# First half of an attention step: another order, other PSUM banks, and queries and keys split apart

**Profiler page.** The page is one execution under the profiler, slowest core; times in us unless marked ns, Lnnn a source line. Parts: engine busy times, 40 slices in busy tenths (PEclk is TensorE's granted clock), DMA queues, the critical chain, the costliest instruction groups (busy, mean ns, idle before and its releaser), DMA issues.

```text
span 865.0 us, 17548 instructions
## 1 busy us (share of the span) xinstructions
PE 761.1 (88%) x6744; PEld 615.5 (71%) x6744; DVE 577.9 (67%) x1051; ACT 397.5 (46%) x779; POOL 386.9 (45%) x619
## 2 busy tenths in 40 slices
PE   2489999947799999999999999998799999999994
PEld 2378888836566777776677777665478888888894
DVE  6958988943677776777877777775256555665642
ACT  5624444424256655555665555554443233333330
POOL 3458999976265543445554444543432012222200
PEclk9699999967699999999999999999799999999998
DMA  7322222103333222223332222330000000000000
GB/s 257 117 61 63 73 63 60 38 1 107 96 91 89 76 64 85 59 83 91 90 85 68 72 79 63 91 91 2 2 1 26 25 18 8 25 25 25 25 25 25
DMA packets 49267, 52.91 MB, mean 61 GB/s; under 512 B 6040, under 2 KB 46752, under 8 KB 49184
## 3 DMA queue, kind: packets, MB, share of 16 engines
q1 hardware_dynamic: 48368, 51.35, 20.2%
q10 hardware_dynamic: 816, 0.44, 0.2%
HBM read 17.78 MB, written 5.24 MB: 27 GB/s over the span
## 4 chain that ended last, share of the span: by engine, by line
PE 65%; POOL 13%; DVE 11%; issue 6%; ACT 2%; DMA 1%; DVEq 0%; SPq 0%; POOLq 0%; ACTq 0%
PE psum L109 12%; PE psum L111 11%; PE psum L110 11%; PE psum L1268 3%; PE psum L1258 3%; PE psum L1257 3%; PE psum L1223 3%; PE psum L1128 3%; POOL y_lo L714 2%; POOL zg L705 2%; POOL xtb L701 2%; PE psum L1218 2%; PE psum L1146 2%; DVE ff_g_hi L1503 2%; PE psum L1209 2%
## 5 line engine op out<-in xcount | busy, mean ns | idle before, releaser
L1358 POOL TENSOR_SCALAR_AFFINE_SELECT prob<-prob 128x256 f32<-128x256 f32 x256 | 129.6, 527 | 133.2 <-ACT prob L925 131.1
L925 ACT ACTIVATE prob<-psum 128x448 f32<-128x448 f32 x256 | 118.3, 550 | 29.5 <-PE psum L1258 29.4
L1477 ACT ACTIVATE ff_g<-psum,b_gelu 128x512 f32<-128x512 f32 x72 | 49.7, 690 | 130.2 <-PE psum L111 129.0
L1503 DVE TENSOR_SCALAR ff_g_hi<-ff_g 128x512 fp32r<-128x512 f32 x72 | 44.4, 617 | 79.1 <-ACT ff_g L1477 79.1
L1045 DVE TENSOR_REDUCE nmax<-psum 128x4 f32<-128x1024 f32 x64 | 78.1, 1221 | 18.1 <-PE psum L1223 18.0
L109 PE MATMUL psum<-w_dn_hi,ff_g_hi 128*128 128x256 f32 x288 | 81.5, 283 | 8.4 <-DVE ff_g_lo L1505 8.4
L110 PE MATMUL psum<-w_dn_lo,ff_g_hi 128*128 128x256 f32 x288 | 80.4, 279 | 0.0
L111 PE MATMUL psum<-w_dn_hi,ff_g_lo 128*128 128x256 f32 x288 | 80.2, 279 | 0.0
L1443 POOL TENSOR_SCALAR ff_ve<-ff_mv 128x4 f32<-128x4 f32 x9 | 2.5, 281 | 151.8 <-DVE ff_mv L1409 151.7
L1258 PE MATMUL psum<-q_st,k_st 99*128 99x288 bf16 x256 | 65.7, 288 | 0.0
L109 PEld LDWEIGHTS psum<-w_dn_hi,ff_g_hi 128*128 128x128 f32 x288 | 54.2, 188 | 15.1 <-DVE ff_g_lo L1505 12.3
(11 more groups left out here) (225 smaller groups left out, 2230.1 us busy)
## 6 DMA issues: line engine op xcount, KB each, us to landing
q_st<-parts SPq DMA_DIRECT2D x96, 144.0 KB, 2.6
k_st<-parts SPq DMA_DIRECT2D x96, 144.0 KB, 2.6
x_raw<-in_x SPq DMA_DIRECT2D x16, 256.0 KB, 2.6
xt_raw<-in_xt SPq DMA_DIRECT2D x16, 256.0 KB, 2.7
out_h<-ff_out SPq DMA_DIRECT2D x16, 256.0 KB, 2.3
v_rep<-v_txt_dram SPq DMA_DIRECT2D x16, 128.0 KB
fold_up<-in_w_exp SPq DMA_DIRECT2D x1, 1028.0 KB, 10.1
fold_dn<-in_w_con SPq DMA_DIRECT2D x1, 1024.0 KB, 5.6
```

Source lines behind the costliest of these rows:

```text
L925: act.activation(prob[:, i % HSLOTS], k.psum[:, SCORE_BANKS[i % 3], 0:W_KT1 + S], ACT.Exp).then_inc(s["exp_done"], 1)
L1358: pool.affine_select(out=v, in_=v, compare_op=ALU.is_ge, fill=0.0, base=0, pattern=[[0, 2], [1, P]], channel_multiplier=-1).then_inc(s["se ...
L1477: act.activation(g[:, c % 2], k.psum[:, UB[c % 2]], ACT.Gelu, bias=k.b_gelu[:, c:c + 1]).then_inc(s["g_ready"], 1)
L1503: dve.tensor_scalar(g_hi[:, c % 2], g[:, c % 2], 1.0, None, ALU.mult).then_inc(s["g_hi"], 1)
```

**Starting point.**

| | before |
|---|---|
| median of 3 runs | 862.91 us (861.87 to 865.98) |
| profiled execution, its own time | 866.74 us |
| span in the profile | 865.0 us |
| busy PE / DVE / ACT / POOL | 761.1 / 577.9 / 397.5 / 386.9 us |
| share of PE in the chain that ended last | 65% |
| granted TensorE clock, mean | 0.951 |
| 165 to 600 us: PE / DVE / ACT / POOL busy | 391.18 / 302.20 / 231.38 / 216.71 us of 435 |

**Task.**

```python
h = token_mixing(x)                          # 16 x 256 x 256
h = jnp.concatenate([h, txt], axis=1)        # 16 x 288 x 256
def attn(x, Wq, bq, Wk, bk, Wv, bv, Wo, bo):
    q, k, v = (split_heads(x @ W + b) for W, b in ...)
    scores = einsum('bhqd,bhkd->bhqk', q, k) / sqrt(16)
    scores = where(causal, scores, -10000.0)
    probs = softmax(scores, axis=-1)
    return einsum('bhqk,bhkd->bhqd', probs, v) ... @ Wo + bo
h = h + attn(layernorm(h), ...)
h = h + ffn(layernorm(h), ...)
```

**Patch.** TensorE's first half of a step goes from "input, maxima, context, values, queries, normalised context, keys, output" to "input, context, maxima, queries, keys, normalised context, values, output". Keys move from banks 4 and 5 to 2 and 3, the normalised context's transposition from 2 and 3 to 4 and 5, the output from 2 (text rows 3) to 7 (text rows 3), the text block of transposed scores from 7 to 6. ScalarE no longer makes float32 copies of queries and keys (`qk`): it writes the highest bfloat16 part from PSUM, and VectorE takes the remainder from PSUM with one instruction per bank; queries and keys are done apart. The factor of the queries is put into their weights, once, by GpSimd. The store of the maxima's rows goes from ScalarE's queue to SyncE's, and the last weighing of values comes before the last block of scores for the maxima.

```diff
@@ prepare, gpsimd
         pool.wait_ge(att_in, 64)
+        pool.tensor_scalar(raw_att[:, 0], raw_att[:, 0], HD ** -0.5, 0.0, ALU.mult, ALU.add).then_inc(q_scaled, 1)
+        pool.wait_ge(q_scaled, 1)
@@ attend
-    qk = sb("qk", [P, 2, 2, S])
+    rest = sb("rest", [P, 2, 2, S])
+    Q_BANKS, K_BANKS, CTX_BANKS, OUT_BANK, OUT_TXT_BANK = (0, 1), (2, 3), (4, 5), 7, 3
@@ sync, step
+            if b := turn.batch(3):
+                sp.wait_ge(s["mT_ready"], b.n + 1)
+                sp.dma_start(q_st[b.stack][SR:SR + NPARTS], mrow[:]).then_inc(mrow_loaded[b.stack], 16)
...
-                for r, ready in enumerate(("part_h", "part_m", "parts_ready")):
-                    sp.wait_ge(s[ready], b.n + 1)
...
+                for x, r in ((0, 0), (0, 1), (1, 0), (0, 2), (1, 1), (1, 2)):
+                    sp.wait_ge(s[("part_h", "part_m", "parts_ready")[r]], b.n * 2 + (x + 1))
...
@@ scalar
-        def leave_qk(b):
...
-                for a in range(2):
-                    last = act.activation(qk[:, x, a], k.psum[:, base + a, 0:S], ACT.Identity,
-                                          bias=k.b_qk[:, x, a:a + 1], scale=scale)
...
-            act.activation(parts[:, 0].rearrange("p x q -> p (x q)"), qk[:].rearrange("p x a q -> p (x a q)"),
-                           ACT.Copy).then_inc(s["part_h"], 1)
+        def leave_high(b, x):
+
+            act.wait_ge(s[("q_ps", "k_ps")[x]], b.n + 1)
+            if x == 0:
+                if starts(b):
+                    guard_mix(act)
+                else:
+                    all_stacked(act, Batch(b.n - 1))
+            for a, ps in enumerate((Q_BANKS, K_BANKS)[x]):
+                last = act.activation(parts[:, 0, x, S * a:S * a + S], k.psum[:, ps, 0:S], ACT.Identity,
+                                      bias=k.b_qk[:, x, a:a + 1])
+            last.then_inc(s["part_h"], 1)
...
         def step(turn):
-            if (b := turn.batch(1)) and not starts(b):
-                round_xt(act, b)
-            if b := turn.batch(3):
-                move_maxima(b)
+            if own_b := turn.batch(1):
+                if not starts(own_b):
+                    round_xt(act, own_b)
+                leave_high(own_b, 0)
+                leave_high(own_b, 1)
...
-            if b := turn.batch(1):
-                leave_qk(b)
@@ vector
-        def split3(b, half):
...
+        def leave_rest(b, x):
+
+            dve.wait_ge(s["part_h"], b.n * 2 + (x + 1))
+            wait_since(dve, s["parts_ready"], (b.n - 1) * 2 + (x + 1))
+            for a, ps in enumerate((Q_BANKS, K_BANKS)[x]):
+                last = dve.scalar_tensor_tensor(out=rest[:, x, a], in0=k.psum[:, ps, 0:S], scalar=k.b_qk[:, x, a:a + 1],
+                                                in1=parts[:, 0, x, S * a:S * a + S], op0=ALU.add, op1=ALU.subtract)
+            last.then_inc(s["rest_h"], 1)
+
+        def split_middle(b, x):
+            dve.wait_ge(s["rest_h"], b.n * 2 + (x + 1))
+            dve.tensor_copy(parts[:, 1, x], rest[:, x].rearrange("p a q -> p (a q)")).then_inc(s["part_m"], 1)
+
+        def split_low(b, x):
+            dve.wait_ge(s["part_m"], b.n * 2 + (x + 1))
+            dve.tensor_tensor(parts[:, 2, x], rest[:, x].rearrange("p a q -> p (a q)"), parts[:, 1, x],
+                              ALU.subtract).then_inc(s["parts_ready"], 1)
...
+            if own_b and not starts(own_b):
+                rest_xt(dve, own_b)
             if probs_b:
                 leave_mrow(probs_b)
-            if own_b and not starts(own_b):
-                rest_xt(dve, own_b)
...
             if out_b:
                 normalise_ctx(out_b)
+            if own_b:
+                leave_rest(own_b, 0)
+                split_middle(own_b, 0)
+                leave_rest(own_b, 1)
+            if out_b:
                 rest_ct(out_b)
...
+            if own_b:
+                split_low(own_b, 0)
             if (next_b := turn.batch(0)) and not starts(next_b):
                 stats(dve, next_b)
             if out_b:
                 add_residual(out_b)
...
                     maxima(max_b, g)
-                if g < 2 and own_b:
-                    split3(own_b, g)
+                if own_b and g < 2:
+                    (split_middle, split_low)[g](own_b, 1)
@@ tensor, turn_ctxn
-            pe.wait_ge(s["mt_max"], min(b.n + 2, BATCH) * GROUPS)
@@ tensor, project_qk, keys
-                wait_since(pe, s["ctxn_ready"], (b.n - 2) * 3)
+                wait_since(pe, s["mt_max"], (b.n - 1) * GROUPS)
+                wait_since(pe, s["mT_ready"], b.n - 1)
@@ tensor, scores_for_max
-                    pe.wait_ge(s["qk_ready"], min(b.n + 2, BATCH))
+                    pe.wait_ge(s["rest_h"], 2 * min(b.n + 2, BATCH))
@@ tensor, scores_transposed
                 if h == 2:
-                    pe.wait_ge(s["expt_done"], b.n + 1)
+                    wait_since(pe, k.h_done, b.n)
@@ tensor, step
             if own_b:
                 turn_xn(own_b)
+            if out_b:
+                turn_ctx(out_b)
             if probs_b:
                 turn_maxima(probs_b)
-            if out_b:
-                turn_ctx(out_b)
-            if max_b:
-                project_v(max_b)
             if own_b:
                 project_qk(own_b, 0)
-            if out_b:
-                turn_ctxn(out_b)
...
                 project_qk(own_b, 1)
...
+            if out_b:
+                turn_ctxn(out_b)
...
+            if max_b:
+                project_v(max_b)
             if out_b:
                 project_out(out_b)
@@
-ORDER = "s0 m0 s1 m1 m2 s2 m3 s3 v0 m4 m5 s4 m6 s5 v1 m7 s6 m8 s7 m9 v2 m10 m11 v3".split()
+ORDER = "s0 m0 s1 m1 m2 s2 m3 s3 v0 m4 m5 s4 m6 s5 v1 m7 s6 m8 s7 m9 v2 m10 v3 m11".split()
```

More of the change, by code:

```diff
@@ L245, in prepare @@
         sem(x) for x in ("up_turned", "up_hi", "up_lo", "dn_hi", "dn_lo"))
-    act_done = sem("prep_act_done")
+    act_done, q_scaled = sem("prep_act_done"), sem("q_scaled")
     steps = []
@@ L763, in attend @@
     ct_lo = sb("ct_lo", [P, 2, 3 * LT + S], F32R)
-    names = ("txt_put v_txt_ps v_txt_out v_txt_stored v_rep_in v_rep_put b_wide b_ps b_out xn_ready xnT_ps xnT_hi xnT_lo q_ps k_ps v_ps qk_ready part_h rest_h part_m rest_m "
+    names = ("txt_put v_txt_ps v_txt_out v_txt_stored v_rep_in v_rep_put b_wide b_ps b_out xn_ready xnT_ps xnT_hi xnT_lo q_ps k_ps v_ps part_h rest_h part_m rest_m "
              "parts_ready v_ready m0_ps m1_ps mt_ps m0_max m1_max mt_max mp_h mr_h mp_m mr_m mp_ready mT_ps mT_ready "
@@ L880, in step @@
                 wait_since(sp, s["st_ps"], (b.n + 1 - STACKS) * NH)
-                for r, ready in enumerate(("part_h", "part_m", "parts_ready")):
-                    sp.wait_ge(s[ready], b.n + 1)
[L883 to L887, removed]
+                for x, r in ((0, 0), (0, 1), (1, 0), (0, 2), (1, 1), (1, 2)):
+                    sp.wait_ge(s[("part_h", "part_m", "parts_ready")[r]], b.n * 2 + (x + 1))
+                    stack, slots = ((q_st[u], SLOTS_Q), (k_st[u], SLOTS_K))[x]
+                    for i, of in enumerate(slots):
+                        if of == r:
+                            sp.dma_start(stack[i:SR:len(slots)].rearrange("d (a t) q -> d a (t q)", t=2),
+                                         parts[:, r, x]).then_inc(stack_loaded[u], 16)
@@ L912, in round_ct @@
             wait_since(act, s["o_ps"], b.n)
-            act.activation(own_columns(ct_hi, b), k.psum[:, 2:4, 0:S], ACT.Copy).then_inc(s["ctxT_hi"], 1)
+            act.activation(own_columns(ct_hi, b), k.psum[:, 4:6, 0:S], ACT.Copy).then_inc(s["ctxT_hi"], 1)
         def exps(b, g):
@@ L918, in exps @@
                 wait_since(act, s["ctx_ps"], b.n * GROUPS)
-                act.activation(prob_txt[:].rearrange("p g q -> p (g q)"), k.psum[:, 7, 0:GROUPS * LT],
+                act.activation(prob_txt[:].rearrange("p g q -> p (g q)"), k.psum[:, 6, 0:GROUPS * LT],
                                ACT.Exp).then_inc(s["expt_done"], 1)
@@ L936, in leave_v @@
                            ACT.Copy).then_inc(s["v_ready"], 1)
-        def move_maxima(b):
-            act.wait_ge(s["mT_ready"], b.n + 1)
-            act.dma_start(q_st[b.stack][SR:SR + NPARTS], mrow[:]).then_inc(mrow_loaded[b.stack], 16)
         def step(turn):
-            if (b := turn.batch(1)) and not starts(b):
-                round_xt(act, b)
-            if b := turn.batch(3):
-                move_maxima(b)
+            if own_b := turn.batch(1):
[3 more added lines that the diff above has]
+                leave_high(own_b, 1)
             if turn.is_step(1):
@@ L1010, in rest_ct @@
             wait_since(dve, s["o_ps"], b.n)
-            dve.tensor_tensor(own_columns(ct_lo, b), k.psum[:, 2:4, 0:S], own_columns(ct_hi, b).bitcast(F32),
+            dve.tensor_tensor(own_columns(ct_lo, b), k.psum[:, 4:6, 0:S], own_columns(ct_hi, b).bitcast(F32),
                               ALU.subtract).then_inc(s["ctxT_lo"], 1)
-        def split3(b, half):
[L1016 to L1026, removed]
```

(58 more changed lines are left out.)

**Effect.** The kernel needs nearly the same time, 0.35% less.

| | before | after |
|---|---|---|
| median of 20 runs each | 862.91 us (860.44 to 865.98) | 859.31 us (858.32 to 862.64) |
| ratio to before | | 0.9965, 95% interval 0.9957 to 0.9973 |
| profiled execution, its own time / span | 866.74 / 865.0 us | 860.61 / 858.9 us |

By the medians the change gains 3.6 us; the ratio of the runs puts it at 0.35%. The two profiled executions differ by 6.1 us: that of before was 3.8 us above the median of its kernel, that of after 1.3 us. Differences between the two traces are read with that in mind.

What follows compares the result with a forecast made beforehand. TensorE was taken to set the pace in the attention stage, at 24.83 us a step. Savings of 0.5 + 0.3 us over 16 steps, less 1 us of preparation, took 862.9 to 851 us, range 842 to 860.

Steps and rivals of the forecast that it cites:

- the swap fills the gap of 0.81 us before the maxima: Attention step, TensorE: twelve context transpositions (1.53 us) run ahead of the maxima's and cover a hole of 0.81 us.
- 0.5 us of the 0.81 remain: Attention step: maxima split about 0.3 us later, rounded input may cost 0.2 to 0.3 us; 0.5 us gain kept.
- nothing is gained in the wait before the output projection: TensorE's 0.18 us wait for ct_lo: rest of context behind four PSUM reads and a cast on VectorE; no gain counted.
- ScalarE's lighter copying brings 0.3 us in the second half: Before the exponentials: half of ScalarE's copying goes, and TensorE's 0.29 us wait on the first exponentials with it.
- the splits on VectorE between the maxima cost TensorE nothing: VectorE loses splits of 1.35, 0.75 and 1.59 us between the maxima, but TensorE didn't wait for them.
- 0.8 us a step, times 16, less 1 us for the preparation: Whole kernel: 0.5 + 0.3 us a step gives 13 us, less 1 us for GpSimd's added scaling; 12 us gained.
- the other side of the forecast: ScalarE and VectorE order, or bank 7, holds TensorE 1.2 us a step: gain gone, about 869 us; slower given 0.08.

**Why the prediction was wrong: one swap was the gain, and the rest of the change took most of it back.**

**The main cause.** The change is two things. The swap on TensorE (transposing the context ahead of the maxima), done alone in the kernel before, gives 848.63 us, 14.4 us less than before, and takes TensorE's waits for the split maxima from 15.2 to 0.7 us. All the rest of the change without the swap gives 875.7 us, 12.3 us more than before. Together they gave 859.31 us: a gain of 3.6 us. The forecast was 851 us, with 842 to 860 as the range and 12 us as the gain; the time lies inside the range, but the gain is under a third of what was forecast.

**That the swap fills the gap of 0.81 us before the maxima: right.** TensorE's waits there fell from 15.2 to 0.9 us in the whole change.

**That 0.5 us of the 0.81 remain, as the later tail of the list delays the maxima and the rounded input: the mechanism was right, and 0.39 us were measured** for the first half of a step (10.45 to 10.06 us). With the old tail put back (the last scores for the maxima ahead of the last weighing of values) the whole step fell from 24.25 to 23.98 us and the time to 857.13 us. So this loss was a choice of the change, not a price of the swap: with the swap alone the step gained all of 0.85 us.

**That nothing is gained in the wait before the output projection: right.** It even cost a little: TensorE's weight loads there waited for ct_lo, the rest of the rounded context, 3.3 us in ten full steps, against 1.8 us before. The reads of PSUM ahead of it on VectorE took 0.51 us each, where 0.4 was reckoned.

**That ScalarE's lighter copying brings 0.3 us in the second half: right in sign, 0.19 us measured** (14.38 to 14.19 us). The first exponential began 0.66 us after the first scores instead of 0.84. That the splits on VectorE between the maxima cost TensorE nothing fits: with the swap alone they stayed there, and the second half took 14.38 us as before while the step gained its 0.85 us in the first half.

**That this makes 0.8 us a step, times 16, less 1 us for the preparation: this step failed.** An ordinary step gained 0.58 us, and one that also projects a text tile 0.30 us or, the last time, 0.01. Nor are there sixteen of them: by the traces, from the start of the fourth batch to that of the last there are eight ordinary steps, three with a text tile, and the first full one, which gained 2.3 us; together 7.55 us, and 2.8 us more came behind them. And the sum had no term for the filling of the pipeline but the 1 us of preparation. By the two traces the change lost 4.25 us up to the start of the fourth batch, and the preparation took only 0.65 us of that, as far as the start of the first input's transposition shows (181.61 to 182.26 us). These traces make a gain of 6.1 us; the medians make 3.6, and the profiled execution before was 3.8 us above its median.

**What the filling lost to.** It lost to the order on VectorE, as far as the runs show it. The statistics of the second batch moved behind queries and keys, 2.28 us later. The cast of the queries, moved forward, met GpSimd as it set rows of ones in the stacked keys, and took 3.16 us instead of 0.46; TensorE stood for 2.75 us. Behind that wait its granted clock was 0.50 of full speed, 1.2 GHz, from 222 to 238 us, where the same product of scores took 0.63 us instead of 0.39, so part of the loss was paid at the lower clock; how much was not tried apart. With the statistics first the kernel took 857.84 us, with two of the settings earlier 859.0 us, with both 857.57 us: in the first and the last of these other casts were blocked instead, and together the repairs give back 1.7 us by the medians. With the settings earlier alone no cast was blocked, TensorE stood for 0.85 us, and the third batch began 2.95 us earlier. The profiled execution kept that lead to the end (span 856.0 us against 858.9), but the five runs lie from 857.72 to 860.33 us, and their median gained only 0.3 us; what this repair is worth stays open.

**That the strict order on ScalarE and VectorE may hold TensorE for 1.2 us a step, the other side of the forecast:** it did so only where the swap was undone, and for another reason: there TensorE waited 1.14 us in a step for the split maxima.

**What stays open.** By the traces the whole change is 10.6 us behind the swap alone: 4.5 us up to the start of the fourth batch, 4.65 us in the twelve steps from there to the start of the last batch, and 1.4 us behind that. Putting the old tail back recovers 2.9 us of the twelve steps; what remains there, with the steps of the text tiles among it, and the 1.4 us of the drain were not tried apart. From 600 to 640 us the granted clock was 0.87 in the whole change and 1.00 with the swap alone (0.83 before), so some of the drain, and of the swap's 14.4 us, may be the clock's; no run separates it.

**What to carry to other kernels.**

Price each part of a bundled change by itself: here one swap of two lines, which needed nothing else, was worth four times the whole. Read the first steps of a software pipeline as stages of their own, since an order that suits the full step can put what the next batch hangs on last while the pipeline fills. And when work is moved to fill a gap, look at what it is followed by: the values' projection had its input ready a step earlier and cost no wait, the queries' had it just too late.

**What the runs showed of the hardware that was not expected.**

A cast of VectorE from float32 to bfloat16, both sides in SBUF, took far longer while GpSimd set three partitions of a buffer: 3.16, 3.18 and 3.19 us instead of 0.46 in three kernels, and 1.43 us a second time in one of them, each time ending 0.31 to 0.32 us after the setting that ran beside it; with GpSimd out of the way it took 0.46 us. It shows in the profile as a long instruction, not as a wait. The Trainium skill, SBUF — State Buffer, section "SBUF: two separate sides", says that VectorE, in a mode that uses two ports or with two inputs in SBUF, and GpSimd share one pair of ports as an exclusive lock, and that the other fully blocks for the whole instruction of the one that started first; the lengths of these casts agree, though no run shows in which mode they ran. The same section says that a VectorE operation with two inputs in SBUF meets that lock only against a GpSimd operation that reads SBUF. The subtraction of 576 columns took its usual 0.75 us while a setting, which reads nothing, ran; that agrees. In the kernel before, a subtraction of 48 columns took 0.93 us instead of 0.21 beside an addition on GpSimd, which agrees too (timeline of the kernel before):

```profile
252.22 1.26 POOL L1337 TENSOR_TENSOR h_all<-h_all,rows 128x512 f32<-128x512 f32 x1
...
252.61 0.93 DVE L1066 TENSOR_TENSOR nmax_rest<-nmax,mparts 128x48 f32<-128x48 f32 x1
```
